# Experts stage in 24 blocks of 500 tokens instead of 32 blocks of 374, with its loops written out

### What does this kernel compute?

```python
def _L0_ffn_ref(x, gate_w, gate_b, w1, b1, w2, b2, gamma, beta):
    gate_logits = x @ gate_w + gate_b
    topk_vals, topk_idx = jax.lax.top_k(gate_logits, K)          # K = 2
    topk_w = jax.nn.softmax(topk_vals, axis=-1)
    h = jax.nn.relu(jnp.einsum('bsh,ehf->bsef', x, w1) + b1)     # 16 experts, 64 -> 128
    expert_out = jnp.einsum('bsef,efh->bseh', h, w2) + b2        # 128 -> 64
    sel = jnp.take_along_axis(expert_out, topk_idx[:, :, :, None], axis=2)
    moe = jnp.sum(topk_w[..., None] * sel, axis=2)
    y = x + moe
    mu = jnp.mean(y, axis=-1, keepdims=True)
    var = jnp.var(y, axis=-1, keepdims=True)
    return (y - mu) / jnp.sqrt(var + EPS) * gamma + beta
...
    h = _L0_tok_ref(x, ...)                                       # [64, 187, 64]
    h = h + _L0_attn_ref(_layernorm(h, axis=-1), ...)
    h = h + _L0_ffn_ref(_layernorm(h, axis=-1), ...)
```

### What was edited?

The experts stage takes 24 blocks of 500 tokens, in four tiles of 125, in place of 32 blocks. Blocks no longer end with a sequence, and 24 x 500 = 12,000 is 32 more than there are tokens: the last block begins 32 tokens earlier and computes and stores these again, after the store before it has landed. Loads and stores become one transfer each instead of two. Every operation that worked on 375 columns now works on 500. A new function `walk_out` writes out every iteration, with no loop and with constants in every wait; the order of the steps in an iteration is unchanged.

```diff
--- before.py
+++ after.py
@@ -880,9 +880,9 @@
 FIRST_REL = (HALF - 1, 2 * HALF - 1)
 EXPERTS, HIDDEN = 16, 128
 MIX_ROWS = 112
-BLOCK = 2 * TOKENS
-TILES, TILE = 3, 125
-LAST_TILE = BLOCK - (TILES - 1) * TILE
+TILES, TILE = 4, 125
+BLOCK = TILES * TILE
+BLOCKS = -(-BATCH * TOKENS // BLOCK)
 RING = 4
 LN_EPS = 1e-5
 
@@ -918,7 +918,7 @@
 
 
 EXPERT = [in_turn(chain) for chain in [
-    [("load", 32, 2.3)],
+    [("load", 16, 2.3)],
     NORMALISE + [("turn", 1, 0.9), ("turned", 1, 0.7)],
     [("logits", 1, 0.4), ("logits_out", 1, 0.3)]
     + [((what, r), 1, 0.35) for r in range(2) for what in RANKING if (what, r) != ("without", 1)]
@@ -928,7 +928,7 @@
     [("front", 0, 2.4)] + [(("pair", p), 2, 1.8) for p in range(EXPERTS // 2)],
     [("moe_out", 1, 0.6), ("turn_back", 1, 0.9), ("begin", 1, 0.4)]
     + NORMALISE + [("gamma", 1, 0.4), ("beta", 1, 0.4), ("sum", 1, 0.4)],
-    [("store", 32, 2.3)]]]
+    [("store", 16, 2.3)]]]
 
 
 def chain_length(chain):
@@ -950,6 +950,15 @@
 
     begins = [(begin, k, n) for k, chain in enumerate(chains) for n, (_, _, begin) in enumerate(chain)]
     return [(k, n) for _, k, n in sorted(begins)]
+
+
+def walk_out(chains, pieces, do):
+
+    order = chains_order(chains)
+    for i in range(pieces + len(chains) - 1):
+        for k, n in order:
+            if 0 <= i - k < pieces:
+                do(k, n, chains[k][n][0], i - k, (i - k) % RING, (i - k) // RING)
 
 
 def walk(eng, chains, pieces, do):
@@ -1427,17 +1436,16 @@
     loaded = [sem(f"loaded_ffn{p}") for p in range(RING)]
     stored = [sem(f"stored_ffn{p}") for p in range(RING)]
     chains = EXPERT
-    blocks = BATCH * TOKENS // BLOCK
+    blocks = BLOCKS
     wide = [TILE, TILES, EXPERTS]
     after_logits = [name for name, _, _ in chains[2]].index("logits_out") + 1
     after_begin = [name for name, _, _ in chains[4]].index("begin") + 1
     first_of_finish = after_begin
 
-    def parts(dram, blk):
-
-        full = (TILES - 1) * TILE
-        rows = dram[blk]
-        return rows[0:full, :].rearrange("(c p) e -> p c e", p=TILE), rows[full:BLOCK, :]
+    def rows_of(dram, blk):
+
+        first = min(blk * BLOCK, BATCH * TOKENS - BLOCK)
+        return dram[first:first + BLOCK, :].rearrange("(c p) e -> p c e", p=TILE)
 
     def tile(c):
         return slice(c * TILE, (c + 1) * TILE)
@@ -1455,22 +1463,19 @@
 
         def do(k, n, name, blk, place, turn):
             if name == "load":
-                first, last = parts(attended, blk)
-
                 if due(count := count_through(chains, 4, blk - RING)):
                     sp.wait_ge(finish_done, count)
-                sp.dma_start(hx[:, place, 0:TILES - 1, :], first).then_inc(loaded[place], 16)
-                sp.dma_start(hx[0:LAST_TILE, place, TILES - 1, :], last).then_inc(loaded[place], 16)
+                sp.dma_start(hx[:, place, :, :], rows_of(attended, blk)).then_inc(loaded[place], 16)
             elif name == "store":
-                first, last = parts(out, blk)
                 sp.wait_ge(finish_done, count_through(chains, 4, blk))
-                sp.dma_start(first, result[:, place, 0:TILES - 1, :]).then_inc(stored[place], 16)
-                sp.dma_start(last, result[0:LAST_TILE, place, TILES - 1, :]).then_inc(stored[place], 16)
-
-        walk(sp, chains, blocks, do)
+                if blk == blocks - 1:
+                    sp.wait_ge(stored[(blk - 1) % RING], 16 * ((blk - 1) // RING + 1))
+                sp.dma_start(rows_of(out, blk), result[:, place, :, :]).then_inc(stored[place], 16)
+
+        walk_out(chains, blocks, do)
 
         for place in range(RING):
-            sp.wait_ge(stored[place], 32 * blocks // RING)
+            sp.wait_ge(stored[place], 16 * blocks // RING)
 
     @block.scalar
     def _(act):
@@ -1516,7 +1521,7 @@
                     act.wait_ge(finish_done, before)
                 act.activation(moeT[:, :], ps_o[:, 0:tokens], ACT.Copy).then_inc(finish_done, 1)
 
-        walk(act, chains, blocks, do)
+        walk_out(chains, blocks, do)
 
     @block.vector
     def _(dve):
@@ -1529,7 +1534,7 @@
             if k == 1 and n < len(NORMALISE):
                 if n == 0:
 
-                    dve.wait_ge(loaded[place], 32 * turn + 32)
+                    dve.wait_ge(loaded[place], 16 * turn + 16)
                     if due(before):
                         dve.wait_ge(token_done, before)
 
@@ -1614,8 +1619,8 @@
                    .then_inc(finish_done, 1)
             elif k == 4 and first_of_finish <= n < first_of_finish + len(NORMALISE):
                 dve.wait_ge(finish_done, before)
-                if n == first_of_finish and due(32 * turn):
-                    dve.wait_ge(stored[place], 32 * turn)
+                if n == first_of_finish and due(16 * turn):
+                    dve.wait_ge(stored[place], 16 * turn)
                 normalise_step(dve, name, before, finish_done, total[:, place, :, :], result[:, place, :, :],
                                square[:, 1, :, :], root[:, 1, :])
             elif name == "gamma":
@@ -1631,7 +1636,7 @@
                 dve.tensor_tensor(result[:, place, :, :], result[:, place, :, :], hx[:, place, :, :], ALU.add)\
                    .then_inc(finish_done, 1)
 
-        walk(dve, chains, blocks, do)
+        walk_out(chains, blocks, do)
 
     @block.gpsimd
     def _(pool):
@@ -1647,7 +1652,7 @@
                 pool.wait_ge(finish_done, before)
                 pool.tensor_tensor(root[:, 1, :], root[:, 1, :], power[:, :], ALU.pow).then_inc(finish_done, 1)
 
-        walk(pool, chains, blocks, do)
+        walk_out(chains, blocks, do)
 
     @block.tensor
     def _(pe):
@@ -1735,7 +1740,7 @@
                                      start=True, stop=True)
                 last.then_inc(finish_done, 1)
 
-        walk(pe, chains, blocks, do)
+        walk_out(chains, blocks, do)
 
 
 
@@ -1753,8 +1758,8 @@
     with ExitStack() as ctx:
         attention(nc, ctx, att, hidden, spread, attended)
     with ExitStack() as ctx:
-        experts(nc, ctx, ffn, attended.rearrange("(n b) l e -> n (b l) e", b=2),
-                out.rearrange("(n b) l e -> n (b l) e", b=2))
+        experts(nc, ctx, ffn, attended.rearrange("n l e -> (n l) e"),
+                out.rearrange("n l e -> (n l) e"))
 
 
 def state_space_arrays(inputs):
```

### What did one profiled run look like?

One profiled execution on the slowest core, in us unless ns is written; L12 is line 12 of the kernel. 1 busy time (PEld: TensorE's weight loads), 2 busy tenths in 40 slices (PEclk: granted clock), 3 DMA queues, 4 the chain that ended last, 5 costly groups with the idle time before them and its releaser, 6 DMA issues. The chain is left out here.

```text
span 8852.1 us, 128988 instructions
## 1 busy us (share of the span) xinstructions
PE 6455.6 (73%) x42757; PEld 2670.3 (30%) x43074; DVE 7238.2 (82%) x7066; ACT 5470.5 (62%) x11302; POOL 6176.4 (70%) x4103
## 2 busy tenths in 40 slices
PE   5677777777777677777777777777776588878888
PEld 1222222222222222222222222222222366653333
DVE  6788888888889889888898888889887577755555
ACT  3566666666667667666676666666665455543333
POOL 4788888888888888888888888888887433320000
PEclk7788887787888888878888888888887555558888
DMA  4778888888888888878888888878886444430000
GB/s 157 246 262 268 268 265 267 272 267 267 265 273 273 271 272 276 270 263 269 269 277 268 272 265 274 268 265 271 274 268 223 129 115 113 112 92 6 8 7 7
DMA packets 979194, 1937.74 MB, mean 219 GB/s; under 512 B 583752, under 2 KB 666701, under 8 KB 978621
## 3 DMA queue, kind: packets, MB, share of 16 engines
q1 hardware_dynamic: 978621, 1930.59, 67.2%
HBM read 1459.47 MB, written 438.45 MB: 214 GB/s over the span
## 5 line engine op out<-in xcount | busy, mean ns | idle before, releaser
L691 DVE TENSOR_TENSOR_SCAN h<-ps_d,b_x 128x750 f32<-128x750 f32 (+1 forms) x3584 | 5901.0, 1701 | 743.0 <-ACT ps_d L597 313.2
L597 ACT ACTIVATE ps_d<-ps_d,decay 128x750 f32<-128x750 f32 (+2 forms) x6144 | 3482.1, 621 | 1958.6 <-PE ps_d L822 1943.0
L728 POOL TENSOR_TENSOR b_x<-b_x,b_in 128x750 f32<-128x750 f32 x2048 | 3290.5, 1649 | 627.6 <-DMA b_x<-u_rows 443.2
L822 PE MATMUL ps_d<-stack,pick 128*128 128x238 bf16 (+6 forms) x9411 | 2000.7, 322 | 1408.6 <-DVE h L691 1314.3
L731 POOL TENSOR_TENSOR b_x<-b_x,b_in 128x750 f32<-128x750 f32 (+1 forms) x1536 | 2473.4, 1643 | 540.3 <-DMA b_x<-u_rows 538.5
L851 PE MATMUL ps_y<-h,c_out 128*32 128x256 f32 x21504 | 1967.9, 454 | 562.1 <-DVE h L691 332.8
L822 PEld LDWEIGHTS ps_d<-stack,pick 128*128 128x128 bf16 x9728 | 728.1, 104 | 2973.9 <-DVE h L691 2092.0
L615 ACT ACTIVATE y_sb<-ps_y 128x512 f32<-128x512 f32 (+1 forms) x1408 | 826.9, 587 | 207.6 <-PE ps_y L851 197.8
L851 PEld LDWEIGHTS ps_y<-h,c_out 128*32 128x32 f32 x21504 | 496.1, 118 | 1397.7 <-ACT y_sb L615 519.0
L1645 POOL TENSOR_TENSOR root_ffn<-root_ffn,power_ffn 125x3 f32<-125x3 f32 x32 | 27.2, 849 | 711.3 <-DVE root_ffn L994 711.3
L1608 DVE TENSOR_TENSOR weighted<-ps_m,active 128x375 f32<-128x375 f32 x512 | 257.5, 545 | 305.0 <-ACT active L1490 302.3
(11 more groups left out here) (159 smaller groups left out, 5592.0 us busy)
## 6 DMA issues: line engine op xcount, KB each, us to landing
b_x<-u_rows SPq DMA_DIRECT2D x1536, 750.0 KB, 5.7
y_scratch<-y_sb SPq DMA_DIRECT2D x384, 768.0 KB, 7.1
b_x<-u_rows SPq DMA_DIRECT2D x256, 748.0 KB, 6.2
spread<-rel_sc SPq DMA_DIRECT2D x128, 423.0 KB
y_scratch<-y_sb SPq DMA_DIRECT2D x128, 384.0 KB, 4.7
pos<-spread SPq DMA_DIRECT2D x128, 280.5 KB
stack<-part SPq DMA_DIRECT2D x96, 187.5 KB, 5.8
y_nat<-y_scratch SPq DMA_DIRECT2D x1024, 12.0 KB, 4.0
```

The lines of the kernel that those rows point to most:

```text
L597: last = act.activation(d, d, ACT.Exp, scale=decay[:, stage, e:e + 1])
L691: dve.tensor_tensor_scan(h[:, g % 2, place * wide:(place + 1) * wide], ps_d[:, d_slot(stage, s), 0:wide], b_x[:, slot, half:half + wide], ...
L728: last = pool.tensor_tensor(b_u, b_u, b_in[0][:, 0:n], ALU.mult)
L822: last = pe.matmul(to[:, a:b], pick[:, r, :], stack[stage][:, q, a - j * n:b - j * n], start=True, stop=True)
```

### How long did it take before?

| | value |
|---|---|
| time, median of 3 runs | 8854.97 us (8846.94 to 8865.82) |
| profiled execution: its own time, and its span | 8854.23 us, 8852.1 us |
| busy in the whole span | PE 73%, DVE 82%, ACT 62%, POOL 70% |
| experts stage | from 7930 us to the end at 8852 us |
| busy in the experts stage (922 us) | PE 757.14 us, DVE 524.52 us, ACT 331.38 us, POOL 54.47 us |
| mean granted TensorE clock in the experts stage | 0.88 of full speed |

### What was predicted before the run?

The experts stage, 922 of 8852 us, was taken as paced by a block's period, part per column, part fixed. Loop 17 plus fixed part 64 minus fill and drain 7 made 74 us less: 8781 us, range 8750 to 8822.

### Did it help?

Run time went down by 1.1%.

The kernel after takes 8756.51 us (median of 4 runs, 8743.71 to 8768.18) against 8855.86 us before (4 runs, 8846.94 to 8865.82). The ratio is 0.9892 with a 95% interval of 0.9879 to 0.9905, so 84 to 107 us less. The profiled execution took 8768.18 us with a span of 8766.4 us; it is the slowest of the four.

The account below looks back on a forecast made before the run.

Parts of the forecast that it names:

- The loop: Experts stage: a looped round of four blocks takes 3.5 us more than written out; five rounds give about 17 us.
- The fixed part of a block: Experts stage: about 8 us per block for issue, ReLU and `weighted`, ranking and normalising, matmuls; 64 us for eight blocks.
- Filling and draining: Ends of the experts stage: filling and draining the pipeline with longer blocks gives back about 7 us.
- The way in which it could have ended slower: Experts stage: VectorE's in-order queue holds `weighted` longer, a block takes 38 us, not 33.8; about 8883 us; slower 0.02.

### Why was the prediction right, and where one of its terms was missing?

The forecast was 8781 us, 74 us less than before, with a range of 8750 to 8822 us. Measured were 8756.5 us, a ratio of 0.9892, about 99 us less by the medians, near the lower end of that range; in the experts stage of the profiles 917.8 us became 827.1, 91 us less. The main cause is that a block has a fixed time beside what grows with its columns, and that eight blocks less spare it eight times. At full clock a block of 375 columns took 25.88 us and one of 500 columns 31.88, so 0.048 us per column and 7.88 us fixed, 63 us for eight blocks. A third size, 250 columns, took 19.96 us at full clock where this line gives 19.88. These three are single blocks at full clock; at 375 columns a kernel in which useless matmuls filled TensorE's waits held that period (25.91 us on the average of 28 blocks), and at 500 columns 31.87 to 31.89 us came in six blocks of 20.

**The loop: 17 us forecast.** Right, and 1 to 3 us too much. With the loops alone written out and the blocks left at 374 tokens, the kernel took 0.9982 of the time before (0.9968 to 0.9995), about 16 us less, and the stage was 15.6 us shorter. The price could be read in the trace of before, since the same block ran there both ways: 27.29 us written out, 112.70 us for four in the loop. The forecast took this round for all five; together they took 559.71 us, 13.9 us more than 20 written-out blocks.

**The fixed part of a block: 8 us forecast, an estimate.** Right as a total, 7.88 us measured, but its division was an estimate that no run confirms as a whole, so that it came this close is partly luck. The forecast gave 1 to 2 us of it to the matmuls. In blocks at full clock TensorE was busy for 15.86, 21.10 and 26.32 us with 250, 375 and 500 columns, which leaves 5.4 us that do not grow with the columns. This is not a price per matmul: issuing nearly every matmul of the pairs as two of 250 columns, almost three times as many extra instructions as the change took away, changed the stage by 1.6 us only (828.7 against 827.1 us, 0.9894 against 0.9892). It goes with the change from one group of matmuls to the next: 0.48 us in a round of a pair's three groups. VectorE has a fixed part as well, 5.5 us of its busy time per block (with the loops alone written out 435.49 us in 27 blocks, 16.13 each, against 19.69 in a block of 500), part of it in the pairs' own multiplications. When 1.96 us were added to its ranking, normalising and mixing steps by cutting each in two, the block grew by 1.5 us at the same clock, so about three quarters of the added time came onto the path. The two parts come to more than 7.9 us together and therefore overlap; how the 7.9 us divide between TensorE, VectorE, ScalarE and the hand-overs was not settled.

**The clock: not in the sum.** This is the step that was missing: the forecast put it at nothing without a reason, and it is about 15 of the 17 us by which the stage's 91 us exceed the forecast 74. The granted clock was 0.89 of 2.4 GHz over the 32 written-out blocks of 374 tokens and 0.94 over the blocks of 500; it moves between two levels, 1.2 and 2.4 GHz, and at the low one a pair's hidden layer of 375 columns took 1.62 in place of 0.90 us. When 28 small, useless matmuls per block filled TensorE's waits in the 32-block kernel, the clock went from 0.89 to 1.00, the period from 27.29 to 25.9 us, and the whole kernel from 0.9982 to 0.9927 of the time before. So the low clock cost 1.41 us x 32 = 45 us with 32 blocks. With 24 it is 33.14 - 31.88 = 1.26 us x 24 = 30 us, an estimate: there the same number of useless matmuls raised the clock only from 0.94 to 0.97 and took 0.61 us off the period, half of the 1.26, and the time did not change measurably (0.9885 against 0.9892). The difference of 15 us and the 63 us of fixed time make 78 us; 32 x 27.29 - 24 x 33.14 is 78 us as well. The Trainium skill (TensorE: Matmul & The Clock Gate, Part 1: The HAM clock gate) says that the low clock is the default and that "activity releases the throttle". The traces agree at 375 columns, where work that computes nothing raised the clock from 0.89 to 1.00, and in part at 500, where it reached 0.97.

**Filling and draining: 7 us forecast as a loss.** Too much by 4 us. The stage of the kernel with 32 written-out blocks and that of the kernel after differ by 902.2 - 827.1 = 75.1 us, 3 us less than the 78 of the periods.

Together: 15.6 (loop) + 63 (fixed) + 15 (clock) - 3 (ends) = 91 us, which is what the stage lost. The timed difference of 84 to 107 us holds it; the rest up to 99 us is within what executions of the same kernel differ by (8743.71 to 8768.18 us).

**The way in which it could have ended slower**, that the fixed order of the steps no longer fits the longer matmuls, did not come about: the blocks took 31.9 to 35.0 us where 38 had been feared. VectorE's multiplication did move up in the chain of waits, from 8.6% to 16.1%, but with the loops alone written out it stood at 13.4% already.

**The mean period is no straight line in the columns.** A line through the mean periods of 375 and 500 columns gave 21.4 us for 250 columns and about 8990 us; the kernel cut into 48 blocks of 250 took 22.94 us a block and 9090.87 us. The mean period contains the clock, and with 48 blocks this was granted at 0.77 only. Block time and clock have to be separated first, and the line is then straight.

### What carries over to other kernels?

When a chain of small dependent steps repeats per block, read its fixed time off two block sizes at the same granted clock, and multiply by the number of blocks spared: columns cost the same in every cut. Read beside it what the clock does to TensorE after its waits, since a cut under which the full clock is granted for more of the time is a gain of its own, here about a fifth of what the longer blocks gave. A loop's price is best read where the same body runs inside and outside the loop, in one trace.

### What did the runs show of the hardware that was not expected?

- Twenty-eight matmuls per block that nobody reads made the 32-block kernel 53 us faster as timed (8852.0 to 8798.71 us, and 42.6 us in the stage), by holding the granted clock at 1.00 in place of 0.89.
- Twice the number of matmuls and weight loads for the same columns cost 0.03 us in 2.56, with matmuls of 250 columns, while 0.48 us of the 2.56 do not grow with the columns.
- An idle stretch of TensorE of 1.30 us stood ahead of a fall of the granted clock to 0.50, and also in a block that kept 1.00: its length alone did not tell which.
- Two independent halves of a VectorE step took 0.48 us together where the whole took 0.42, though single steps read as 150 ns fixed. A step cut in two cost less than the fixed time of one instruction suggests.
